# A Perceiver layer on one core: weight means in two GpSimd trees, an identity made on the core, another order of the first loads

## The chip, the cores and the metric

One core of a Trainium2 chip runs the kernel in one launch. The metric is device time in microseconds. The engines are called as the profile calls them: PE is TensorE (PEld its weight loads), DVE is VectorE, ACT is ScalarE, POOL is GpSimd, SP is SyncE, whose queue issues most of the DMAs.

## The reference

64 query tokens of width 128 attend to 6272 context rows of width 128, with 16 heads of 64, without a softmax, with unit-length queries and keys. A small attention with decay and an FFN with dequantised weights follow. All in float32:

```python
x = x + xattn(layernorm(x), ctx, ctx, ...)      # below
x = x + attn(layernorm(x), ...)                 # scores * causal * gamma**i, 16 heads of 8
x = x + 0.5 * (silu(layernorm(x) @ fc1 + b) @ fc2 + b)

# xattn
Qn, Kn, Vn = (layernorm(t) * g + b for t in (Q, K, V))
q, k, v = Qn @ wq, Kn @ wk, Vn @ wv              # split in 16 heads of 64
out = (l2norm(q) @ l2norm(k).T) @ v              # no softmax
x = Q + out @ wo + bo
return x + gelu(layernorm(x) @ w1 + b1) @ w2 + b2
```

## The kernel before

Since there is no softmax, the kernel sums G = z^T kn over the context, where z is the normalised context tile and kn its unit-length keys, and brings values, queries and output weights in afterwards. The 6272 rows are 49 tiles of 128. Tile 0 is done alone (the "lead", with tile 1 loaded beside it), the rest in 12 groups of four in a ring of three buffers.

**Before the loop.** SP issues the DMAs in a fixed order (lines 355 to 378): the constants with the identity and the columns (`cst_col`), the lead's two tiles, the rest of group 0, group 1, `wv`; it then waits for groups 0 and 1 and issues group 2 and all later weights. ACT's queue issues the two halves of `wk`. PE runs `WARM` products on zeros (L1057), then folds the layernorm gain and shift into `wk`: `fold` is a 128x128 matrix that DVE makes of identity and columns (L785 to L789), and PE multiplies it with both halves of `wk` (L1069). ACT and DVE split the result into a rounded high part and the rest (`wk_hi` L630, `wk_lo` L804). The lead's tiles go through bn_stats, deviation (ACT) and reciprocal (DVE); POOL makes z (L403), PE transposes it (L973), ACT and DVE split it in high and low (L558, L752), and `first_keys` multiplies.

**The loop, tile s (line 1106).** PE makes the keys with three products in each of two halves (L1012 to L1014), ACT squares them (L585), DVE sums by heads (L759), ACT takes roots (L594), DVE inverts and scales (L767, L775), ACT rounds kn (L570), POOL takes the rest kn_lo (L449), and PE adds three products per half to G (L1042, L1043, L1051). The first tiles and some late halves are added in full precision (L1025, L1038). Once per group POOL shifts and splits z (L409, L412, L418, L421), ACT and POOL make it (L578), and PE transposes both parts (L983). Each engine's order is written out by hand; semaphores connect them.

**On POOL, between the first splits of z and its loop**, stands a tree that gives the means of 13 weight blocks (8 of `wo`, 4 of `w2`, one of the last attention's output) over 128 columns: seven halving adds and a scaling (L435, L439, L442, `w_part` and `w_mean`). Behind it POOL's loop begins with tile 2; at tile 4 it makes `xq` (L510) from the scalars x_r that DVE gives (L835), and then shifts group 2's z (`z_shift`), for which ACT's `make_z` waits.

**After the loop.** POOL takes the means out of the weights (`centre`, L522), sums the residual terms (`x_raw`, L533), and does the decay table (`weight_extra` 4 to 7, up to `decay_heads` L487) and the dequantised FFN weights (0 to 3). DVE centres rows (`centre_rows`, L900). PE's helpers are `turned` (L1129, adds rows against the identity, transposed), `product` (L1134, two products of 64 weight columns each into two halves of the partitions), `variance`, and `hold_clock` (L1139, products on zeros). The last layernorm's variance is one product with all 128 weight columns, its moving side repeated twice (L1247); behind it PE does the offsets of the last hidden layer (L1134 with `fc_d`) and four `hold_clock` products. Its scaled input is hatT (DVE L954).

Of the kernel before, what the change touches and what calls it, by code (L numbers as in the profile page):

```python
# [27 lines left out]
P = 128  # L28
# [23 lines left out]
WARM = 8  # L52
# [9 lines left out]
C_ID, C_CAUSAL, C_HEAD, C_GRP = 0, 128, 192, 196  # L62
CCW = 200
# [8 lines left out]
def build_kernel(nc, x, ctx_rows, wq, wk, wv, wo, w1, w2, wqT, wkT, wvT, woT, fc1, fc2, cols_consts, rows,  # L72
                 chunk_select, bias_rows, out):
    ctx = ExitStack()
    with ctx:
# [3 lines left out]
        def sem(name):  # L79
            return ctx.enter_context(nc.semaphore(name))  # L80


        cst_col = sb("cst_col", [P, CCW + CW])
        cst = cst_col[:, 0:CCW]
        col = cst_col[:, CCW:CCW + CW]
# [10 lines left out]
        ident = cst[:, C_ID:C_ID + P]  # L96
# [4 lines left out]
        one_zero = sb("one_zero", [P, 2])  # L101
        z_lo = sb("z_lo", [P, RING, GROUP, D], F32R)
# [17 lines left out]
        fold_d = sb("fold_d", [P, 2])  # L120
# [114 lines left out]

        fold_ready = sem("fold_ready")
        wkf_ready = sem("wkf_ready")
# [26 lines left out]
        one_zero_ready = sem("one_zero_ready")  # L264
        eps_ready = sem("eps_ready")
# [88 lines left out]
        def _(sp):  # L354
            sp.dma_start(cst_col[:, :], cols_consts).then_inc(in_small, 16)
            sp.dma_start(ctx_s[:, LEAD, 0:2, :], ctx_v[:, 0:2, :]).then_inc(ctx_in[LEAD], 16)
            sp.dma_start(ctx_s[:, 0, 1:GROUP, :], ctx_v[:, 2:1 + GROUP, :]).then_inc(ctx_in[0], 16)
            sp.dma_start(ctx_s[:, 1, :, :], ctx_v[:, 1 + GROUP:1 + 2 * GROUP, :]).then_inc(ctx_in[1], 16)
# [10 lines left out]
            sp.dma_start(sel[:, :], chunk_select).then_inc(in_tail_w, 16)  # L369
            sp.dma_start(biasT[:, :], bias_rows).then_inc(in_bias, 16)  # L370
# [17 lines left out]
        def _(pool):  # L388
            nc.gpsimd.memset(half_neg[:, :], -0.5).then_inc(pool_step, 1)
# [9 lines left out]
            def first_z(slot, places, group):  # L399

                pool.wait_ge(zc_ready, group + 2)
                for j in places:
                    nc.gpsimd.tensor_scalar(z[:, slot, j, :], ctx_s[:, slot, j, :], ln_r[:, slot, j:j + 1],  # L403
                                            ln_c[:, slot, j:j + 1], ALU.mult, ALU.add).then_inc(z_ready, 1)

            def z_shift(group, first=0):
# [4 lines left out]
                pool.wait_ge(mr_ready, group + 2)  # L411
# [12 lines left out]
            first_z(LEAD, range(2), -1)  # L424
# [27 lines left out]
            def weight_extra(j):  # L452
# [17 lines left out]
                elif j == 4:  # L470
                    pool.wait_ge(in_small, 16)
# [61 lines left out]
            nc.gpsimd.tensor_tensor(x_raw[:, :], x_rows[:, 0, :], x_rows[:, 1, :], ALU.add).then_inc(raw_ready, 1)  # L533
            centre(PAIRS, OUT_W).then_inc(w2_c_ready, 1)
# [5 lines left out]
        def _(act):  # L540
# [31 lines left out]
            def make_z(group, places):  # L572
                slot = group % RING
                act.wait_ge(zc_ready, group + 2)
# [149 lines left out]
        def _(dve):  # L724
# [15 lines left out]
            def lead_scalars():  # L740
# [67 lines left out]
            weight_low(0)  # L808
            rstd(0, 0, first=1)
            zT_low(2, 1, end=1)  # L810
# [497 lines left out]
```

## Time and profile before

| | us |
|---|---|
| three runs | 186.03, 186.24 (median), 188.59 |
| the profiled execution | 187.44 |
| its span in the trace | 185.6 |

The profiled execution is 1.84 us longer than its span, and 1.20 us above the median. In the trace's views each row has a start (us from the span's start), a duration, the engine, the line of the kernel, the operation and tiles; in brackets stands how long the engine had been idle and what released it.

### The profile page before, as it was taken

What the parts mean: (1) busy time and instruction counts of PE and PEld (TensorE: products, weight loads), DVE (VectorE), ACT (ScalarE), POOL (GpSimd) and SP (SyncE); (2) the same over time, 40 slices, a digit from 0 to 9 for tenths busy, and PEclk for the clock granted to TensorE, in tenths of its full rate; (3) what the DMA queues carried; (4) which work ended last, traced back from release to release, by engine and by line L of the source; (5) the groups of instructions that cost most, each with busy time, mean ns of one, the idle gap of its engine ahead of it and who ended that gap; (6) DMA issues with size and microseconds to landing.
All of it is one profiled execution on the core that took longest, in us unless ns stands there. A gap on an engine that the chain in (4) does not pass through costs nothing.

```text
span 185.6 us, 3301 instructions
## 1 busy us (share of the span) xinstructions
PE 178.7 (96%) x1000; PEld 133.4 (72%) x1000; DVE 162.3 (87%) x455; ACT 152.4 (82%) x395; POOL 152.6 (82%) x151
## 2 busy tenths in 40 slices
PE   7999997999999999999999999999999999999894
PEld 2455664768886788888888888788878788678663
DVE  1799979999989989999999999999999999954541
ACT  3466679998999999999999999999899888337241
POOL 2226988998979989999999999999988989898300
PEclk9999999999999999999999999999999999999969
DMA  5899402002002002020020100000000000000000
GB/s 157 292 301 348 153 0 57 5 0 57 2 0 60 2 2 57 0 60 0 0 57 0 50 10 4 0 0 0 0 4 2 0 2 0 0 5 4 0 4 7
DMA packets 5906, 7.88 MB, mean 42 GB/s; under 512 B 496, under 2 KB 3576, under 8 KB 5888
## 3 DMA queue, kind: packets, MB, share of 16 engines
q1 hardware_dynamic: 5520, 7.11, 12.6%
q10 hardware_dynamic: 368, 0.56, 0.9%
q8 instruction: 8, 0.13, 0.3%
q14 instruction: 10, 0.08, 0.2%
HBM read 7.63 MB, written 0.03 MB: 41 GB/s over the span
## 4 chain that ended last, share of the span: by engine, by line
PE 70%; POOL 10%; DVE 8%; ACT 7%; issue 2%; DMA 2%; POOLq 0%; ACTq 0%
PE ps L1012 9%; PE ps L1051 9%; PE ps L1014 9%; PE ps L1013 9%; PE ps L1043 9%; PE ps L1042 8%; PE ps L983 3%; PE ps L1134 3%; POOL kn_lo L449 3%; POOL z_lo L421 2%; ACT kn_hi L570 2%; DVE kn L775 2%; PE ps L1038 2%; DMA cst_col<-in_cols_consts 2%; DVE n L759 2%
## 5 line engine op out<-in xcount | busy, mean ns | idle before, releaser
L449 POOL TENSOR_TENSOR kn_lo<-kn,kn_hi 128x1024 fp32r<-128x1024 f32 (+1 forms) x45 | 103.5, 2310 | 6.0 <-ACT kn_hi L570 5.7
L775 DVE SCALAR_TENSOR_TENSOR kn<-rinv,ps 128x512 f32<-128x512 f32 x98 | 66.3, 677 | 1.7
L759 DVE TENSOR_REDUCE n<-k_sq 128x8 f32<-128x512 f32 x98 | 62.7, 679 | 3.0 <-ACT k_sq L585 2.5
L585 ACT ACTIVATE k_sq<-ps 128x512 f32<-128x512 f32 x98 | 53.8, 597 | 2.3 <-PE ps L1014 0.8
L570 ACT ACTIVATE kn_hi<-kn 128x512 fp32r<-128x512 f32 x86 | 54.1, 638 | 1.3 <-DVE kn L775 0.2
L1012 PE MATMUL ps<-wk_lo,zT_hi 128*128 128x512 f32 x96 | 40.4, 420 | 0.2 <-DVE zT_lo L752 0.2
L1014 PE MATMUL ps<-wk_hi,zT_hi 128*128 128x512 f32 x96 | 37.9, 395 | 0.0
L1013 PE MATMUL ps<-wk_hi,zT_lo 128*128 128x512 f32 x96 | 37.9, 394 | 0.0
L1042 PE MATMUL ps<-kn_hi,z_lo 128*128 128x512 f32 x86 | 35.7, 415 | 1.1 <-ACT kn_hi L570 1.1
L1043 PE MATMUL ps<-kn_hi,z_hi 128*128 128x512 f32 x86 | 33.9, 395 | 0.0
L1051 PE MATMUL ps<-kn_lo,z_hi 128*128 128x512 f32 x86 | 27.1, 395 | 0.0
L594 ACT ACTIVATE nrm<-n 128x8 f32<-128x8 f32 x98 | 20.8, 213 | 4.6 <-DVE n L759 4.6
L1012 PEld LDWEIGHTS ps<-wk_lo,zT_hi 128*128 128x128 f32 x96 | 18.0, 188 | 6.9 <-issue 2.4
L1042 PEld LDWEIGHTS ps<-kn_hi,z_lo 128*128 128x128 f32 x86 | 16.1, 188 | 7.1 <-issue 2.4
L1014 PEld LDWEIGHTS ps<-wk_hi,zT_hi 128*128 128x128 f32 x96 | 18.0, 188 | 4.4
L1013 PEld LDWEIGHTS ps<-wk_hi,zT_lo 128*128 128x128 f32 x96 | 18.1, 188 | 3.8 <-issue 0.4
L578 ACT ACTIVATE z<-ctx_s,ln_c,ln_r 128x128 f32<-128x128 f32 x42 | 18.5, 496 | 1.2 <-POOL ln_c L412 1.2
L1043 PEld LDWEIGHTS ps<-kn_hi,z_hi 128*128 128x128 f32 x86 | 16.2, 188 | 4.3 <-issue 1.0
L1051 PEld LDWEIGHTS ps<-kn_lo,z_hi 128*128 128x128 f32 x86 | 16.1, 188 | 3.8
L767 DVE RECIPROCAL rinv<-nrm 128x8 f32<-128x8 f32 x98 | 18.8, 192 | 0.0
L421 POOL TENSOR_TENSOR z_lo<-z,z_hi 128x512 fp32r<-128x512 f32 (+1 forms) x12 | 15.0, 1251 | 1.0
L727 DVE BATCH_NORM_STATS2 bn<-ctx_s 128x6 f32<-128x128 f32 x49 | 11.7, 250 | 0.2 <-DMA ctx_s<-in_ctx 0.2
(187 smaller groups left out, 186.1 us busy)
## 6 DMA issues: line engine op xcount, KB each, us to landing
ctx_s<-in_ctx SPq DMA_DIRECT2D x11, 256.0 KB, 2.8
row<-in_rows SPq DMA_DIRECT2D x1, 832.0 KB, 7.1
wk_s<-in_wk ACTq DMA_DIRECT2D x2, 256.0 KB, 4.0
wv_s<-in_wv SPq DMA_DIRECT2D x1, 512.0 KB, 5.7
wq_s<-in_wq SPq DMA_DIRECT2D x1, 512.0 KB, 4.1
out_w<-in_wo SPq DMA_DIRECT2D x1, 512.0 KB
fc_q<-in_fc SPq DMA_DIRECT2D x2, 256.0 KB, 4.9
out_w<-in_w SPq DMA_DIRECT2D x1, 256.0 KB
```

The costliest lines, as they stand in the source:

```text
L449: nc.gpsimd.tensor_tensor(kn_lo[:, buf, at:INNER], kn[:, buf, at:INNER], kn_hi[:, buf, at:INNER].bitcast(F32), ALU.subtract).then_inc(kn_l ...
L570: nc.scalar.activation(kn_hi[:, buf, c], kn[:, buf, c], ACT.Copy).then_inc(kn_hi_ready[half], 1)
L585: nc.scalar.activation(k_sq[:, buf, half * HALF:(half + 1) * HALF], k_ps[buf][:, half, :], ACT.Square).then_inc(sq_ready, 1)
L594: nc.scalar.activation(nrm[:, buf, half * HH:(half + 1) * HH], n2[:, buf, half * HH:(half + 1) * HH], ACT.Sqrt).then_inc(nrm_ready, 1)
L759: nc.vector.tensor_reduce(n2[:, buf, half * HH:(half + 1) * HH], heads(k_sq[:, sq, :])[:, half * HH:(half + 1) * HH, :], AX_X, ALU.add).th ...
L775: nc.vector.scalar_tensor_tensor(heads(kn[:, buf, :])[:, h, :], rinv[:, buf, h].unsqueeze(2).broadcast_to([P, HH, XD]), 1.0 / TINY, k_ps[k ...
L1012: mm(o, hi, wk_lo[:, c], start=True, stop=False)
L1013: mm(o, lo, wk_hi[:, c], start=False, stop=False)
L1014: mm(o, hi, wk_hi[:, c], start=False, stop=True).then_inc(k_ready, 1)
L1042: mm(o, z_lo[:, slot, place, :], kn_hi[:, buf, c], start=False, stop=False)
L1043: mm(o, z_hi[:, slot, place, :], kn_hi[:, buf, c], start=False, stop=False)
L1051: last = mm(o, z_hi[:, slot, place, :], kn_lo[:, buf, c], start=False, stop=False)
```

## The change

The identity isn't loaded but made by POOL (a memset and an `affine_select`), and the loads come in another order. `fold` is made by POOL and ACT. The lead's z is transposed without its shift of one, which is added on the way out of PSUM. The tree over 13 weight blocks becomes one over 8 at the old place and one over 5 behind `x_raw`. `turned` and the last variance work in blocks of 64 weight columns. `hold_clock` gets two more places and one product less at the old one; one product on zeros is added at the start.

The start value and the DMAs of SP:

```diff
-WARM = 8
+WARM = 9
...
-            sp.dma_start(cst_col[:, :], cols_consts).then_inc(in_small, 16)
             sp.dma_start(ctx_s[:, LEAD, 0:2, :], ctx_v[:, 0:2, :]).then_inc(ctx_in[LEAD], 16)
+            sp.dma_start(col[:, :], cols).then_inc(in_small, 16)
             sp.dma_start(ctx_s[:, 0, 1:GROUP, :], ctx_v[:, 2:1 + GROUP, :]).then_inc(ctx_in[0], 16)
+            sp.wait_ge(ctx_in[LEAD], 16)
...
+            sp.dma_start(cst[:, :], consts).then_inc(in_tail_w, 16)
```

POOL, at the start and in the tree:

```diff
+            nc.gpsimd.memset(ones_sq[:, :], 1.0).then_inc(eye_step, 1)
+            pool.wait_ge(eye_step, 1)
+            nc.gpsimd.affine_select(ident, ones_sq[:, :], [[-1, P]], ALU.is_equal, 0.0, base=0,
+                                    channel_multiplier=1).then_inc(eye_ready, 1)
...
-            first_z(LEAD, range(2), -1)
+            pool.wait_ge(in_small, 16)
+            nc.gpsimd.tensor_scalar(fold_d[:, :], col[:, 1:2], col[:, 0:1], 1.0 / D, ALU.subtract,
+                                    ALU.mult).then_inc(fold_d_ready, 1)
+            pool.wait_ge(eye_ready, 1)
+            nc.gpsimd.tensor_scalar(ident_r[:, :], ident, 1.0, 0.0, ALU.mult, ALU.add).then_inc(ident_ready, 1)
+            for j in range(2):
+                pool.wait_ge(x_hat_ready, j + 1)
+                nc.gpsimd.tensor_scalar(z[:, LEAD, j, :], x_hat[:, j, :], 1.0, 1.0, ALU.mult, ALU.add).then_inc(z_ready, 1)
...
-            pool.wait_ge(in_tail_w, 16 * 7)
-            nc.gpsimd.tensor_tensor(w_part[:, :, 0:64], out_w[:, :, 0:64], out_w[:, :, 64:D], ALU.add).then_inc(w_part_ready, 1)
-            for step in range(1, 7):
-                n, at = D >> (step + 1), D - (D >> (step - 1))
-                pool.wait_ge(w_part_ready, step)
-                nc.gpsimd.tensor_tensor(w_part[:, :, at + 2 * n:at + 3 * n], w_part[:, :, at:at + n],
-                                        w_part[:, :, at + n:at + 2 * n], ALU.add).then_inc(w_part_ready, 1)
-            pool.wait_ge(w_part_ready, 7)
-            nc.gpsimd.tensor_scalar(w_mean[:, :], w_part[:, :, D - 2], 1.0 / D, 0.0, ALU.mult, ALU.add).then_inc(w_mean_ready, 1)
+            def weight_means(first, end, steps):
+
+                w, part = slice(first, end), w_part[:, first:end, :]
+                nc.gpsimd.tensor_tensor(part[:, :, 0:64], out_w[:, w, 0:64], out_w[:, w, 64:D], ALU.add).then_inc(w_part_ready, 1)
+                for step in range(1, 7):
+                    n, at = D >> (step + 1), D - (D >> (step - 1))
+                    pool.wait_ge(w_part_ready, steps + step)
+                    nc.gpsimd.tensor_tensor(part[:, :, at + 2 * n:at + 3 * n], part[:, :, at:at + n],
+                                            part[:, :, at + n:at + 2 * n], ALU.add).then_inc(w_part_ready, 1)
+                pool.wait_ge(w_part_ready, steps + 7)
+                nc.gpsimd.tensor_scalar(w_mean[:, w], part[:, :, D - 2], 1.0 / D, 0.0, ALU.mult, ALU.add).then_inc(w_mean_ready, 1)
+
+            pool.wait_ge(in_tail_w, 16 * 8)
+            weight_means(0, PAIRS, 0)
...
+            weight_means(PAIRS, OUT_W, 7)
+            pool.wait_ge(w_mean_ready, 2)
```

ACT, before the loop:

```diff
+            def lead_high(j, bank):
+
+                act.wait_ge(zT_ready, j + 1)
+                act.wait_ge(one_zero_ready, 1)
+                nc.scalar.activation(zT_hi[:, 2, j * P:(j + 1) * P], ps[:, bank, j * P:(j + 1) * P], ACT.Identity,
+                                     bias=one_zero[:, 0:1], scale=1.0).then_inc(hi_ready, 1)
+
+            act.wait_ge(in_small, 16)
+            act.wait_ge(eye_ready, 1)
+            act.wait_ge(fold_d_ready, 1)
+            nc.scalar.activation(fold[:, :], ident, ACT.Identity, bias=fold_d[:, :], scale=col[:, 0:1]).then_inc(fold_ready, 1)
             group_std(LEAD, -1, end=2)
             weight_high(0)
-            zT_high(2, 1, end=1)
+            lead_high(0, 6)
             group_std(0, 0, first=1)
             weight_high(1)
-            zT_high(2, 2, first=1, end=2, bank=7)
+            lead_high(1, 7)
```

DVE, before the loop:

```diff
+            def lead_hats():
 
                 dve.wait_ge(r_ready, 1)
-                nc.vector.tensor_tensor(ln_mr[:, LEAD, 0:2], mv[:, LEAD, 0:2, 0], ln_r[:, LEAD, 0:2],
-                                        ALU.mult).then_inc(mr_ready, 1)
-                dve.wait_ge(mr_ready, 1)
-                nc.vector.tensor_scalar(ln_c[:, LEAD, 0:2], ln_mr[:, LEAD, 0:2], -1.0, 1.0,
-                                        ALU.mult, ALU.add).then_inc(zc_ready, 1)
+                for j in range(2):
+                    nc.vector.tensor_scalar(x_hat[:, j, :], ctx_s[:, LEAD, j, :], mv[:, LEAD, j, 0:1], ln_r[:, LEAD, j:j + 1],
+                                            ALU.subtract, ALU.mult).then_inc(x_hat_ready, 1)
+
+            def lead_low(j, bank):
+
+                dve.wait_ge(hi_ready, j + 1)
+                c = slice(j * P, (j + 1) * P)
+                nc.vector.scalar_tensor_tensor(zT_lo[:, 2, c], ps[:, bank, c], 1.0, zT_hi[:, 2, c].bitcast(F32),
+                                               ALU.add, ALU.subtract).then_inc(lo_ready, 1)
...
-            dve.wait_ge(in_small, 16)
-            nc.vector.tensor_tensor(fold_d[:, 0:1], col[:, 1:2], col[:, 0:1], ALU.subtract).then_inc(fold_ready, 1)
-            dve.wait_ge(fold_ready, 1)
-            nc.vector.tensor_scalar(fold_d[:, 1:2], fold_d[:, 0:1], 1.0 / D, None, ALU.mult).then_inc(fold_ready, 1)
-            dve.wait_ge(fold_ready, 2)
-            nc.vector.tensor_scalar(fold[:, :], ident, col[:, 0:1], fold_d[:, 1:2], ALU.mult, ALU.add).then_inc(fold_ready, 1)
             dve.wait_ge(ctx_in[LEAD], 16)
             stats(LEAD, range(2))
             dve.wait_ge(bn_ready, 2)
             aggregate(LEAD, range(2))
-            nc.vector.tensor_copy(ident_r[:, :], ident).then_inc(ident_ready, 1)
             rstd(LEAD, -1, end=2)
-            lead_scalars()
+            lead_hats()
...
+            lead_low(0, 6)
             rstd(0, 0, first=1)
-            zT_low(2, 1, end=1)
             weight_low(1)
-            zT_low(2, 2, first=1, end=2, bank=7)
+            lead_low(1, 7)
```

PE, before the loop and after it:

```diff
+            def lead_transpose(j, bank):
+                pe.wait_ge(x_hat_ready, j + 1)
+                nc.tensor.transpose(ps[:, bank, j * P:(j + 1) * P], x_hat[:, j, :], ident).then_inc(zT_ready, 1)
+
+            def fold_keys(half):
+                pe.wait_ge(in_wk[half], 16)
+                mm(k_ps[1][:, half, :], fold[:, :], wk_s[:, half * HALF:(half + 1) * HALF], start=True,
+                   stop=True).then_inc(wkf_ready, 1)
...
-            pe.wait_ge(fold_ready, 3)
-            for half in range(2):
-                pe.wait_ge(in_wk[half], 16)
-                mm(k_ps[1][:, half, :], fold[:, :], wk_s[:, half * HALF:(half + 1) * HALF], start=True,
-                   stop=True).then_inc(wkf_ready, 1)
-            transposes(LEAD, 1, end=1)
-            transposes(LEAD, 2, first=1, end=2, bank=7)
-            first_keys(0)
-            first_keys(1)
+            pe.wait_ge(fold_ready, 1)
+            pe.wait_ge(eye_ready, 1)
+            fold_keys(0)
+            lead_transpose(0, 6)
+            fold_keys(1)
+            first_high(0)
+            lead_transpose(1, 7)
+            first_rest(0)
+            first_high(1)
+            first_rest(1)
...
-                mm(into, rows, ident[0:TOK, 0:TOK], start=start, stop=stop, skip_group_check=True)
+                for at in (0, TOK):
+                    mm(into[at:at + TOK, :], rows[:, at:at + TOK], ident[0:TOK, 0:TOK], start=start, stop=stop,
+                       skip_group_check=True)
...
+            hold_clock(3)
...
+            hold_clock(2)
             pe.wait_ge(ln_sq_ready, 3)
-            mm(var2T, ones_d[:, :], ln_sq[:, 2, :].unsqueeze(1).broadcast_to([P, 2, TOK]), start=False, stop=True,
-               skip_group_check=True).then_inc(var_ps, 1)
+            for scale in range(2):
+                last = product(var2T[:, scale * TOK:(scale + 1) * TOK], ones_d, ln_sq[:, 2, :], stop=True)
+            last.then_inc(var_ps, 1)
             pe.wait_ge(fc1_ready, 1)
             hidden_offset(fc1_d, 5)
-            hold_clock(4)
+            hold_clock(3)
```

The readers of the constants (the decay table on POOL, the query heads on DVE, the output products on PE) wait for eight loads of `in_tail_w` instead of seven or of `in_small`. `first_high` and `first_rest` are the three products of `first_keys`, taken apart. The three `hold_clock` products stand between the 32 products of `wo` into `rawT` and the wait for the second hatT; the two stand behind the last product into `rawT`, ahead of the wait for the last squares.

## Rows read from the trace of the kernel before

**Rows 1.** The page: the chain that ended last, by engine.

```profile
PE 70%; POOL 10%; DVE 8%; ACT 7%; issue 2%; DMA 2%; POOLq 0%; ACTq 0%
```

**Rows 2.** Timeline: PE's transposes once per group, tiles 4, 8, 20 and 24.

```profile
19.37 0.86 PE L983 MATMUL ps<-ident_r,z_hi 128*128 128x128 f32 x4
...
34.27 0.51 PE L983 MATMUL ps<-ident_r,z_hi 128*128 128x128 f32 x4 [0.17 <-POOL z_lo L421]
...
73.05 0.46 PE L983 MATMUL ps<-ident_r,z_hi 128*128 128x128 f32 x4
...
84.92 0.46 PE L983 MATMUL ps<-ident_r,z_hi 128*128 128x128 f32 x4
```

**Rows 3.** Chain of waits through POOL's tree: start, duration, what.

```profile
19.79 1.96 POOL w_part L435
...
24.52 0.24 POOL w_part L439
...
25.36 0.78 POOL xq L510
```

**Rows 4.** Timeline behind the tree: DVE's x_r and ACT's next z.

```profile
23.61 0.15 DVE L835 RECIPROCAL x_r<-x_std 64x2 f32<-64x2 f32 x1
...
26.62 0.88 ACT L578 ACTIVATE z<-ctx_s,ln_c,ln_r 128x128 f32<-128x128 f32 x2 [1.24 <-POOL ln_c L412]
```

**Rows 5.** DMA issues: tile, queue, count, size, median us to landing.

```profile
ctx_s<-in_ctx SPq DMA_DIRECT2D x1, 128.0 KB, 3.9
cst_col<-in_cols_consts SPq DMA_DIRECT2D x1, 104.5 KB, 3.4
...
xs<-in_x ACTq DMA_DIRECT2D x1, 32.0 KB, 4.7
```

**Rows 6.** Timeline of the start, 0 to 9 us.

```profile
1.25 3.60 PE L1057 MATMUL ps<-zeros 128*128 128x512 bf16 x8 [1.25 <-DVE zeros L782]
...
4.12 0.16 DVE L785 TENSOR_TENSOR fold_d<-cst_col 128x1 f32<-128x1 f32 x1 [2.92 <-DMA cst_col<-in_cols_consts]
...
4.90 0.50 PEld L1069 LDWEIGHTS ps<-wk_s,fold 128*128 128x128 f32 x2 [0.96 <-DVE fold L789]
...
7.01 0.60 ACT L630 ACTIVATE wk_hi<-ps 128x512 fp32r<-128x512 f32 x1 [0.83 <-PE ps L1069]
...
8.03 0.28 ACT L558 ACTIVATE zT_hi<-ps 128x128 fp32r<-128x128 f32 x1 [0.42 <-PE ps L973]
```

**Rows 7.** Chain of waits at the end: start, duration, what.

```profile
170.26 0.36 PE ps L1129 x2
170.62 0.64 PE ps L1134 x16
...
171.82 0.36 PE ps L1134 x4
...
178.31 0.80 PE ps L1247 x2
179.11 1.05 PE ps L1134 x16
180.16 0.97 PE ps L1139 x4
```

**Rows 8.** Stretch 178 to 179 us: length, busy PE, PEld, DVE, ACT, POOL, granted clock, DMA, GB/s.

```profile
178.00:179.00 1.00, 0.90 (x6) 0.52 (x4) 0.00 (x0) 0.22 (x1) 0.00 (x0) 0.50 0.00 0
```

**Rows 9.** Timeline of the end, POOL and DVE.

```profile
160.68 2.04 POOL L522 TENSOR_TENSOR out_c<-out_w,w_mean 128x512 f32<-128x512 f32 x2
...
161.99 0.80 DVE L900 TENSOR_SCALAR centred<-xl_bo,c_mv 64x128 f32<-64x128 f32 x1
...
167.34 0.26 DVE L900 TENSOR_SCALAR centred<-x_b,c_mv 64x128 f32<-64x128 f32 x1
...
168.82 0.61 POOL L487 TENSOR_TENSOR decay_heads<-decay,cst_col 128x256 f32<-128x256 f32 x1
...
173.95 0.48 DVE L935 SCALAR_TENSOR_TENSOR q_heads<-ps,cst_col,decay_heads 128x256 f32<-128x256 f32 x1 [0.52 <-PE ps L1134]
...
180.04 0.28 DVE L954 SCALAR_TENSOR_TENSOR hatT<-ps,fc_gain,t_r 128x64 f32<-128x64 f32 x1
```

More of the change, by code:

```diff
@@ L59 @@
 RW = 1664
-C_ID, C_CAUSAL, C_HEAD, C_GRP = 0, 128, 192, 196
-CCW = 200
+C_CAUSAL, C_HEAD, C_GRP = 0, 64, 68
+CCW = 72
 SLOTS = 8
@@ L69, with build_kernel @@
 WHOLE_UNTIL = TILES - 4
-def build_kernel(nc, x, ctx_rows, wq, wk, wv, wo, w1, w2, wqT, wkT, wvT, woT, fc1, fc2, cols_consts, rows,
+def build_kernel(nc, x, ctx_rows, wq, wk, wv, wo, w1, w2, wqT, wkT, wvT, woT, fc1, fc2, cols, consts, rows,
                  chunk_select, bias_rows, out):
@@ L80, in sem @@
             return ctx.enter_context(nc.semaphore(name))
-        cst_col = sb("cst_col", [P, CCW + CW])
-        cst = cst_col[:, 0:CCW]
-        col = cst_col[:, CCW:CCW + CW]
+        cst = sb("cst", [P, CCW])
+        col = sb("col", [P, CW])
+        ones_sq = sb("ones_sq", [P, P])
+        ident_s = sb("ident", [P, P])
         row = sb("row", [P, RW])
@@ L101, in build_kernel @@
         one_zero = sb("one_zero", [P, 2])
+        x_hat = sb("x_hat", [P, 2, D])
         z_lo = sb("z_lo", [P, RING, GROUP, D], F32R)
@@ L118, in build_kernel @@
         kn_lo = sb("kn_lo", [P, KN, INNER], F32R)
-        fold_d = sb("fold_d", [P, 2])
+        fold_d = sb("fold_d", [P, 1])
         fold = sb("fold", [P, P])
@@ L234, in build_kernel @@
         g_added = sem("g_added")
+        fold_d_ready = sem("fold_d_ready")
         fold_ready = sem("fold_ready")
+        x_hat_ready = sem("x_hat_ready")
         wkf_ready = sem("wkf_ready")
@@ L264, in build_kernel @@
         one_zero_ready = sem("one_zero_ready")
+        eye_step = sem("eye_step")
+        eye_ready = sem("eye_ready")
         eps_ready = sem("eps_ready")
@@ L399, in first_z @@
             def first_z(slot, places, group):
-                pool.wait_ge(zc_ready, group + 2)
+                pool.wait_ge(zc_ready, group + 1)
                 for j in places:
@@ L410, in z_shift @@
                                         ALU.mult).then_inc(mr_ready, 1)
-                pool.wait_ge(mr_ready, group + 2)
+                pool.wait_ge(mr_ready, group + 1)
                 nc.gpsimd.tensor_tensor(ln_c[:, slot, first:GROUP], one_zero[:, 0:1].broadcast_to([P, GROUP - first]),
@@ L573, in make_z @@
                 slot = group % RING
-                act.wait_ge(zc_ready, group + 2)
+                act.wait_ge(zc_ready, group + 1)
                 if group >= RING:
@@ L933, in _ @@
             dve.wait_ge(decay_ready, 1)
+            dve.wait_ge(in_tail_w, 16 * 8)
             dve.wait_ge(qkv_ps, 1)
@@ L984, in transposes_split, with first_high, first_rest @@
                 last.then_inc(zT_ready, 1)
-            def first_keys(half):
-                c = slice(half * HALF, (half + 1) * HALF)
-                o = k_ps[0][:, half, :]
-                hi, lo = zT_hi[:, 2, 0:P], zT_lo[:, 2, 0:P]
+            def lead_transpose(j, bank):
[5 more added lines that the diff above has]
+                   stop=True).then_inc(wkf_ready, 1)
+            def first_high(half):
                 pe.wait_ge(hi_ready, 1)
                 pe.wait_ge(wk_hi_ready, half + 1)
-                mm(o, hi, wk_hi[:, c], start=True, stop=False)
+                mm(k_ps[0][:, half, :], zT_hi[:, 2, 0:P], wk_hi[:, half * HALF:(half + 1) * HALF], start=True, stop=False)
+            def first_rest(half):
+                c = slice(half * HALF, (half + 1) * HALF)
                 pe.wait_ge(wk_lo_ready, half + 1)
-                mm(o, hi, wk_lo[:, c], start=False, stop=False)
+                mm(k_ps[0][:, half, :], zT_hi[:, 2, 0:P], wk_lo[:, c], start=False, stop=False)
                 pe.wait_ge(lo_ready, 1)
-                mm(o, lo, wk_hi[:, c], start=False, stop=True).then_inc(k_ready, 1)
+                mm(k_ps[0][:, half, :], zT_lo[:, 2, 0:P], wk_hi[:, c], start=False, stop=True).then_inc(k_ready, 1)
             def keys(s, halves=(0, 1), set_no=None):
@@ L1294 @@
         "wkT": lay(np.asarray(L0_attn_Wk).T), "wvT": lay(np.asarray(L0_attn_Wv).T), "woT": lay(np.asarray(L0_attn_Wo).T.reshape(2, 2, ROWG, AD, D).transpose(2, 1, 0, 3, 4).reshape(P, D)),
-        "fc1": lay(L0_ffn_fc1_q), "fc2": lay(L0_ffn_fc2_q), "cols_consts": lay(np.concatenate([consts, cols], axis=1)), "rows": lay(rows),
+        "fc1": lay(L0_ffn_fc1_q), "fc2": lay(L0_ffn_fc2_q), "cols": lay(cols), "consts": consts, "rows": lay(rows),
         "chunk_select": chunk_select,
```

8 lines of the change are left out of this document (3 added, 5 removed).

## The prediction

> **What bounds the kernel now.** I read the page's chain first: 70% of the span lies on PE, 10% on POOL, 8% on DVE and 7% on ACT [rows 1]. So PE sets the pace, but not everywhere; the question is where. The second view is PE's transposes, one set per group of four tiles [rows 2]. In the steady part two sets start 11.87 us apart (73.05 and 84.92), and the reader should see no idle time ahead of them. From tile 4 to tile 8 it is 14.90 us (19.37 to 34.27), and ahead of the second PE sat idle for POOL's z_lo. The excess is 3.03 us; a part is work (an add in full precision, a query transpose), so at most 3.0 us are to be had there. The third view is the chain through that stretch: POOL is inside the tree of weight means from 19.79 until xq starts at 25.36, 5.57 us, with nothing between [rows 3]. Behind the tree POOL owes group 2's z scalars, and ACT, which works in its written order, sits idle 1.24 us for them until 26.62 [rows 4]. The last view is the tail, where everything waits for one small thing at a time; there the granted clock is 0.50, the lower level of 1.2 GHz, at 178 us [rows 8].
>
> **The tree, first part.** Its adds are proportional to their elements: 832 take 1.96 us and 26 take 0.24 [rows 3], so one element costs (1.96 - 0.24) / 806 = 2.13 ns. Seven steps over 13 blocks add 832 + 416 + ... + 13 = 1651 elements; over 8 blocks it is 1016. That saves 635 x 2.13 ns = 1.35 us, as many instructions remain as before. The tree then ends at 24.0; xq also needs x_r, which is there at 23.61 + 0.15 = 23.76, so that wait is just not late. ACT's idle time of 1.24 us is smaller than 1.35, so ACT gains all of its 1.24 and no more. I take 1.2 us for the path. It reaches the end if nothing else holds PE in its place up to 34.27, and behind that each engine has the same work at the same distances. The bounds are 1.35 above, and 0.4 below, if ACT or DVE, which are nearly full there too, become what is late next.
>
> **The tree, second part.** By the same arithmetic five blocks (635 elements) cost 5.57 - 1016 x 2.13 ns = 3.4 us, now behind x_raw. The whole queue behind it on POOL moves: the centring of w2, the decay table, four dequantising instructions. The nearest need is DVE's q_heads. decay_heads ends at 168.82 + 0.61 = 169.43 and would end at 172.8; q_heads starts at 173.95, released by PE [rows 9], and will want to start some 0.5 us earlier (below). So 0.6 us of cover are left, and I cost it at nothing. Bounds: nothing, and 1.6 us if five blocks cost what thirteen do (5.57 - 3.4 = 2.2, less the cover of 0.6).
>
> **The start.** Before, fold is ready for PE at 4.90 [rows 6]: cst_col landed 3.4 us after the first issue [rows 5]. Now the lead is the first load, and the columns lie behind it in the same queue. The lead (128 KB) should land as cst_col (104.5 KB) did plus a little, at 4.2 to 4.3; the columns are 4.5 KB in 128 pieces and I put them at 4.5. Their bounds: 4.1, and 5.9 if they take 4.7 us from their issue at 1.2, as the small xs did [rows 5]. Then POOL makes fold_d (0.2, as DVE's 0.16 [rows 6]) and ACT makes fold (0.44, half of its 0.88 for two tiles of that size [rows 4]), each with its hand-over of 0.05: 5.3, or 0.4 later than before. The ninth product on zeros does not bind: eight took 3.60, so nine end at 1.25 + 4.05 = 5.3 at the latest. The other new things on POOL (a memset, `affine_select`, ident_r, the two z) have no row; the nearest is the tree's first add, 1.96 us at 832 elements, thus about 0.3 us for 128 and surely under 2. POOL waits for the columns in any case, so the identity costs nothing.
>
> What PE wins back is order. Before, both halves of fold x wk precede the transpose, so that ACT's first high part of z starts at 8.03 after an idle time of 0.42 [rows 6]. Now the transpose stands between the halves, and ACT can go straight from wk_hi, which started at 7.01 and took 0.60, to it. With the first half of fold x wk 0.1 to 0.4 later, ACT is at z at 7.7 to 8.0 instead of 8.03. I take a gain of 0.1 us, with bounds of a gain of 0.4 (fold at 4.9) and a loss of 0.5 (columns at 5.9). SP's new wait for the lead delays group 1 by some 2 us at issue, wv and everything behind it by less; what SP does next waits for group 1 in any case. The constants now sit in the queue of the tail weights, wanted first by the tree at 19.8. I cost both at nothing; wv is read only behind the second tile's first keys, and it costs something only if it lands after them.
>
> **The tail's products.** Of the four places where rows are added against the identity, one is shown: two instructions of 128 weight columns take 0.36 us of PE, and the sixteen of 64 columns behind it 0.64, 0.04 each [rows 7]. Four instructions of 64 columns then cost 0.16, a gain of 0.20. At three of the four PE itself is the chain; at the fourth it waits for the squares anyhow, and I count 0.1. Sum 0.7 us, bounds 0 (if 64 rows against 64 columns behave like the wide ones) and 0.8. The three new `hold_clock` products lie in a gap ahead of the second hatT: nothing at the full clock, where they should take half of the 0.24 each of the old ones [rows 7]; up to 0.3 at the half one.
>
> **The last variance.** Before, at the half clock, PE spends 0.80 us on the variance, 1.05 on sixteen offset products and 0.97 on four `hold_clock` products, and only then takes the hidden layer: 2.82 us [rows 7]. Its input, hatT, was ready at 180.04 + 0.28 = 180.32 [rows 9], 2.01 us after the variance began, so the last 0.8 us are `hold_clock` alone. After, at the half clock: the two new `hold_clock` products (0.24 each) run 0.15 us into the path, eight variance products cost 8 x 0.066 = 0.53 (1.05 / 16 each), the offsets 1.05, three `hold_clock` 0.73, together 2.46: a gain of 0.36. At the full clock four variance products took 0.36 [rows 7], eight take 0.36 + 4 x 0.04 = 0.5 instead of 0.8, hatT is there after 0.5 + (2.01 - 0.80) = 1.7, and PE is free before that (0.3 + 0.64 + three times half of 0.24): a gain of 1.1. Which of the two holds depends on whether the clock stays up. Before it fell after a stretch of small products with gaps between them; the change fills one gap and shortens the work by little. I take the half clock, as the trace has it.
>
> **Sum.** 1.2 + 0.1 + 0.7 + 0.36 = 2.36 us. The profiled execution would go from 187.44 to 185.1; it stands 1.20 above the median of the three runs, and the median would go from 186.24 to 183.9.
>
> **Rivals.** *The clock stays at 2.4 GHz to the end*: 1.1 instead of 0.36, 183.1. For it: five more products on zeros ahead of where it fell. Against it: the products of the small attention remain as they are.
>
> *ACT or DVE take POOL's place behind the tree*: the first part is worth 0.4 instead of 1.2, 184.7. For it: all engines are near full in the loop, 7 and 8% of the chain lie on them [rows 1]. Against it: ACT was idle just there [rows 4].
>
> *POOL's late work gets in DVE's way.* DVE's centring of a row took 0.80 us while POOL was centring weights, and 0.26 with POOL on small things [rows 9]: it ended as POOL's pair did. Now the centring of w2, 1.2 us long, starts at 167.4, right where DVE centres the next two rows (167.34). If POOL comes first, DVE is 0.5 us late with the first layernorm's scaling: 184.4. Against it: DVE gains 0.2 us on POOL by the shorter products.
> The Trainium skill ("SBUF — State Buffer", "Who interferes with whom") says that a VectorE `tensor_scalar` that uses its second port pair and a GpSimd instruction shut each other out for a whole instruction, whoever came first winning. By that rule the late tree is a risk that the diff brings in, with the price just named; if the two don't meet, the rule changes nothing.
>
> *Slower than before: the columns land late.* They hang behind the lead in the queue, and POOL, ACT and PE hang on them in series. Each us beyond 4.5 costs about one us at the start. From 6.9 on it eats the 2.36 us, and at 7.4 the time is 186.8. For it: 128 pieces of 36 bytes are a form that no row shows. Against it: xs, small too and behind the 512 KB of wk, took 4.7 us [rows 5], and that gives 5.9.
>
> **How the numbers follow.** Chances: my forecast 0.50 (183.9), the clock stays up 0.24 (183.1), ACT or DVE 0.14 (184.7), DVE behind POOL 0.08 (184.4), late columns 0.04 (186.8). The likeliest gives 183.9. The good ends (1.35 + 0.4 + 0.8 + 1.1) make 3.65 us, 182.6; a start that loses 0.5 with a tree worth 0.4 and all else as forecast makes 185.3. I give 182.5 to 185.3. A change of 2%, 3.7 us, is about what a measurement of this kernel can tell from none. Faster by more than that needs all the good ends at once: 0.10. Slower by more than 2% has no case of its own: 0.01. Within it: 0.89.
>
> **What would show it.** Right: xq starts at about 24.0 and right behind x_r; ACT's wait for group 2's z is gone; PE's sets of tiles 4 and 8 lie 13.7 us apart instead of 14.90; decay_heads ends before q_heads is asked for; `turned` takes 0.16. Wrong: fold's product starts after 5.6; PE's sets still lie over 14.4 apart; DVE waits for decay_heads; a row centring of 0.8 us or more at 167; the variance's result takes as long in eight pieces as in two.

## The result and the profile after

| | median us (range, runs) | ratio to before [95%] |
|---|---|---|
| before, beside it | 186.28 (186.03 to 188.59, 4) | |
| after | 184.47 (184.40 to 184.59, 4) | 0.9894 [0.9854, 0.9935] |
| after, a second time (experiment 9) | 184.44 (184.37 to 184.90, 4) | 0.9900 [0.9878, 0.9921] |

The change takes 1.8 us, 1.0%. The forecast was 2.3 us less (183.9), in a range that holds 184.47. The profiled execution of after took 184.44 us, with a span of 182.7.

The chain by engine, on the page of after. POOL had 10% [rows 1] and now has 5%; DVE rose from 8% to 13%:

```profile
PE 68%; DVE 13%; ACT 8%; POOL 5%; DMA 2%; issue 2%; SPq 0%; ACTq 0%; POOLq 0%
```

PE's sets of transposes, timeline of after. Tile 4 to tile 8 is now 13.53 us in place of 14.90 [rows 2], and the later distance is unchanged (83.09 - 71.21 = 11.88 against 11.87), so what is won before tile 8 stays won:

```profile
18.90 0.86 PE L1018 MATMUL ps<-ident_r,z_hi 128*128 128x128 f32 x4
...
32.43 0.50 PE L1018 MATMUL ps<-ident_r,z_hi 128*128 128x128 f32 x4 [0.16 <-POOL z_lo L433]
...
71.21 0.46 PE L1018 MATMUL ps<-ident_r,z_hi 128*128 128x128 f32 x4
...
83.09 0.46 PE L1018 MATMUL ps<-ident_r,z_hi 128*128 128x128 f32 x4
```

The tree and what waited for it, timeline of after. From the tree's start to xq it is 23.47 - 19.27 = 4.20 us where it was 5.57 [rows 3]. ACT's z has no bracket: its idle time of 1.24 us [rows 4] is gone, and it starts 24.78 - 24.68 = 0.10 us after the start of the instruction ahead of it:

```profile
19.27 1.29 POOL L455 TENSOR_TENSOR w_part<-out_w 128x512 f32<-128x512 f32 x1
...
23.13 0.15 DVE L869 RECIPROCAL x_r<-x_std 64x2 f32<-64x2 f32 x1
...
23.29 0.21 POOL L462 TENSOR_SCALAR w_mean<-w_part 128x8 f32<-128x8 f32 x1
23.47 0.82 POOL L533 TENSOR_SCALAR xq<-xs,x_mv,x_r 64x128 f32<-64x128 f32 x1
...
24.68 0.22 ACT L619 ACTIVATE nrm<-n 128x8 f32<-128x8 f32 x1
24.78 0.89 ACT L603 ACTIVATE z<-ctx_s,ln_c,ln_r 128x128 f32<-128x128 f32 x2
```

In the kernel before, the instruction ahead of z was this one (timeline), and z followed at 26.62 [rows 4], 1.46 us from start to start:

```profile
25.16 0.22 ACT L594 ACTIVATE nrm<-n 128x8 f32<-128x8 f32 x1
```

The start, timeline of after. The columns landed at 4.69, fold was ready at 5.71, and PE had been idle 0.45 us. Before, the fold product stood at 4.90 and ACT's z at 8.03 [rows 6]:

```profile
4.79 0.31 POOL L437 TENSOR_SCALAR fold_d<-col 128x1 f32<-128x1 f32 x1 [2.58 <-DMA col<-in_cols]
...
5.22 0.49 ACT L668 ACTIVATE fold<-ident,fold_d,col 128x128 f32<-128x128 f32 x1 [2.01 <-POOL fold_d L437]
...
5.77 1.13 PE L1027 MATMUL ps<-wk_s,fold 128*128 128x512 f32 x2 [0.45 <-ACT fold L668]
...
7.43 0.36 ACT L662 ACTIVATE zT_hi<-ps,one_zero 128x128 fp32r<-128x128 f32 x1
```

The end of the chain of waits in after (start, duration, what). L1175 is `turned`, L1186 `hold_clock`, L1181 at 176.18 the variance. The chain leaves PE at 176.59 and goes through DVE: first reciprocal, hatT, second reciprocal, uT, x_uT, and only then the last products. The hidden layer isn't on it:

```profile
162.17 0.26 PE ps L1175 x4
...
171.06 0.43 PE ps L1186 x3
...
175.86 0.32 PE ps L1186 x2
176.18 0.41 PE ps L1181 x8
...
176.61 0.29 ACT t_std L721
...
177.50 0.28 DVE hatT L989
177.79 0.47 DVE t_r L941
...
178.28 0.24 DVE uT L992
...
178.82 0.43 PE ps L1305 x2
179.25 0.89 PE ps L1310 x8
```

### The profile page after: what moved, and what is told of

It reads as the page before. It is cut to its first block, busy times and chain, and to the rows that moved or that the text cites. A ratio compares the mean times of both kernels' runs of the same rounds, so it can differ in the third digit from the quotient of the medians.

```text
span 182.7 us, 3353 instructions
## 1 busy us (share of the span) xinstructions
PE 176.6 (97%) x1019; PEld 132.0 (72%) x1019; DVE 161.7 (88%) x451; ACT 152.7 (84%) x396; POOL 154.7 (85%) x163
## 4 chain that ended last, share of the span: by engine, by line
PE 68%; DVE 13%; ACT 8%; POOL 5%; DMA 2%; issue 2%; SPq 0%; ACTq 0%; POOLq 0%
PE ps L1056 9%; PE ps L1095 9%; PE ps L1058 9%; PE ps L1057 9%; PE ps L1087 9%; PE ps L1086 9%; PE ps L1018 3%; DVE kn L816 3%; DVE n L800 3%; PE ps L1181 3%; ACT kn_hi L595 3%; POOL kn_lo L472 3%; ACT k_sq L610 2%; DMA col<-in_cols 2%; PE ps L1082 2%
```

## The experiments

Each kernel was run beside the kernel before on the same chip; the first four share one chip, the next four a second, the last four a third. Besides the ratios I read two lengths from each trace: from PE's set of tile 4 to that of tile 8, and the tail, from PE's first product of 16 behind the loop to the start of y_out. At the full clock, the tail is 18.91 us before (experiment 1) and 18.66 us after.

**1. The kernel before, again.** No edit.

> The kernel before, unchanged, timed against itself. Its profiled execution of the first trace took 187.44 us, 1.2 over the median of 186.3, and had the granted clock at 0.50 from 177.6 to 181.0 us. Theory A (the profiled execution was the exception: the clock usually stays up in the tail, and the half-clock stretch costs the 1.2 us): the runs lie at 186.1 to 186.4 with a mean clock over 0.995, and those above 187 have a mean clock of about 0.99. Rival (the profiling itself costs about 1 us): the profiled execution is again 1 us over the timed ones, with no difference in the clock.

186.17 us (185.90 to 186.56, 12 runs), ratio 0.9991 [0.9976, 1.0006]. This is the run that corrects my reading. Its profiled execution took 186.14 us with the clock at 1.0 throughout; in the stretch 178 to 179 us where the forecast's trace had 0.50 [rows 8] it reads (columns as there):

```profile
178.00:179.00 1.00, 1.00 (x21) 0.86 (x20) 0.55 (x1) 0.85 (x2) 0.00 (x0) 1.00 0.08 16
```

The execution that the forecast was worked out from (187.44 us) was thus an exception: its tail was 19.70 us instead of 18.91, and its first sets of transposes were 0.55 us late (the four products of fold x wk took 2.98 us there and 2.35 here). The control's sets, timeline, 14.88 us apart:

```profile
18.82 0.86 PE L983 MATMUL ps<-ident_r,z_hi 128*128 128x128 f32 x4
...
33.70 0.51 PE L983 MATMUL ps<-ident_r,z_hi 128*128 128x128 f32 x4
```

And the end of its chain of waits:

```profile
163.45 0.36 PE ps L1129 x2
...
177.61 0.50 PE ps L1247 x2
...
178.13 0.29 ACT t_std L685
...
179.03 0.28 DVE hatT L954
179.31 0.47 DVE t_r L907
...
180.34 0.43 PE ps L1255 x2
```

From t_std to y_out it is 181.69 - 178.13 = 3.56 us, and 180.16 - 176.61 = 3.55 in after: behind the variance nothing was won.

**2. After, with the whole tree in front.**

```diff
-            weight_means(0, PAIRS, 0)
+            weight_means(0, OUT_W, 0)
...
-            weight_means(PAIRS, OUT_W, 7)
-            pool.wait_ge(w_mean_ready, 2)
```

> The changed kernel with all 13 blocks in one tree at the old place, so only the split is undone. Theory A (the POOL queue in front of the loop sets PE's progress up to tile 8, and the split is worth what it takes off POOL): 1.3 us slower than the changed kernel, 185.8, and the sets of transposes of tiles 4 and 8 are 14.9 us apart again instead of 13.5. Rival (ACT or DVE would have set the pace anyway): 0.4 us slower, 184.9, and the sets are under 14.2 apart.

185.91 us (12 runs), ratio 0.9968 [0.9943, 0.9994]. The sets are 14.93 us apart again, with the same start and tail as after:

```profile
18.76 0.86 PE L1016 MATMUL ps<-ident_r,z_hi 128*128 128x128 f32 x4
...
33.69 0.51 PE L1016 MATMUL ps<-ident_r,z_hi 128*128 128x128 f32 x4 [0.16 <-POOL z_lo L433]
```

The split is worth 185.91 - 184.47 = 1.44 us by the medians, 1.38 by the ratios to before (0.9968 against 0.9894), and 14.93 - 13.53 = 1.40 by the traces.

**3. Before, with the split tree alone.** `weight_means(0, PAIRS, 0)` at the old place, `weight_means(PAIRS, OUT_W, 7)` behind `x_raw`.

> The kernel before with nothing changed but the split of the tree. Theory A (the split is the main part of the gain): 1.3 us faster than before, 185.0. Rival (the start and the tail carry the gain): at most 0.5 us faster, 185.8. If the late tree gets in the way of the tail, DVE waits for decay_heads or the centring of rows takes over 0.5 us there, and the gain is smaller by the same.

185.02 us (184.90 to 185.32, 6 runs), ratio 0.9928 [0.9901, 0.9955]; sets 13.54 apart. That is 1.15 us below the control, while the sets gained 1.34; the tail grew from 18.91 to 19.01 (why: experiment 5).

**4. After, with the start of before** (loads, identity, fold, lead), the tail's edits kept.

> The changed kernel with the start of the kernel before: its loads, identity, fold and order of the first tiles; split tree and new tail are kept. Theory A (the new order at the start is worth the 0.47 us by which the set of tile 4 comes earlier in the changed kernel's trace): 0.5 us slower than the changed kernel, 184.9 to 185.0. Rival (the trace of the changed kernel had PE's clock up earlier by chance, and the order itself gives nothing, since its first product of fold starts 0.9 us later): no difference, 184.5.

184.66 us (184.43 to 184.87, 6 runs), ratio 0.9906 [0.9881, 0.9930]; sets 13.55 apart, tail 18.66. The new start is worth 0.2 us by the medians, less than the intervals of the two ratios, and not the 0.5 expected. PE's set of tile 4 stands at 18.82 to 19.37 in the four traces with the start of before, and at 18.76 to 18.98 in four traces with that of after (experiments 2, 5, 9 and after itself), with three more at 19.53 to 21.03 (experiments 6 to 8, see experiments 9 to 12); that the new order gains anything isn't shown. Against experiment 3, which has the wide products, the tail's edits are worth 0.36 us (tail 19.01 to 18.66).

**5. After, with `turned` and the last variance wide again.**

```diff
-                for at in (0, TOK):
-                    mm(into[at:at + TOK, :], rows[:, at:at + TOK], ident[0:TOK, 0:TOK], ...)
+                mm(into, rows, ident[0:TOK, 0:TOK], start=start, stop=stop, skip_group_check=True)
...
-            for scale in range(2):
-                last = product(var2T[:, scale * TOK:(scale + 1) * TOK], ones_d, ln_sq[:, 2, :], stop=True)
+            mm(var2T, ones_d[:, :], ln_sq[:, 2, :].unsqueeze(1).broadcast_to([P, 2, TOK]), ...)
```

> The changed kernel with `turned` and the last variance in one product of 128 weight columns again; holds, tree and start stay. Theory A (from the traces at the full clock: four narrow products of `turned` take 0.26 us against 0.36 for two wide ones, at three places on PE's chain, and the variance is no shorter in front of the second reciprocal): 0.3 to 0.4 us slower than the changed kernel, 184.8. Rival (the 0.2 per place and 0.3 for the variance of the prediction): 0.9 us slower, 185.4.

185.03 us (12 runs), ratio 0.9932 [0.9900, 0.9963]; tail 19.01 instead of 18.66. Each `turned` on the chain takes 0.36 instead of 0.26, at three places. The variance gives nothing: its two wide products behind the two `hold_clock` products take 0.39 us of the chain, the eight narrow ones of after 0.41. The rest is a wait that the wide form lets in. POOL and DVE, timeline of this kernel, and below it the same two instructions in after:

```profile
165.85 1.26 POOL L545 TENSOR_TENSOR out_c<-out_w,w_mean 128x640 f32<-128x640 f32 x1
165.87 1.32 DVE L934 TENSOR_SCALAR centred<-row,c_mv 64x128 f32<-64x128 f32 x1
```

```profile
165.56 0.28 DVE L934 TENSOR_SCALAR centred<-row,c_mv 64x128 f32<-64x128 f32 x1
...
165.64 1.31 POOL L545 TENSOR_TENSOR out_c<-out_w,w_mean 128x640 f32<-128x640 f32 x1
```

DVE's centring takes 1.32 us when POOL's began 0.02 us ahead of it, and 0.28 when DVE was ahead by 0.08. In the first case the reciprocal begins at 167.11, where POOL's instruction ends, though its input was there at 166.97. That is 0.14 us where after has 0.03, so 0.1 us is lost. Experiment 3 shows the same pair (165.63 and 165.65, 1.32 us). In all nine traces with the late tree and the narrow `turned`, DVE is ahead by 0.07 to 0.10 us and takes 0.27 or 0.28. So the rival of DVE behind POOL is real, and after escapes it by 0.08 us.

The Trainium skill ("SBUF — State Buffer", "Who interferes with whom") says that a VectorE `tensor_scalar` in a mode that uses the second port pair and a GpSimd instruction shut each other out for a whole instruction, whoever issued first going first. By that rule DVE waits POOL's instruction out, and these traces agree, with 1.32 against 0.28 us.

**6. After, without the new `hold_clock` places** (the old four at the old place).

> The changed kernel with hold_clock at the old place only, four products. Theory A (the clock mostly stays up without them, and the two new holds delay the last variance by 0.1 us): 0.0 to 0.1 us faster than the changed kernel, 184.4, with one run in some ten about 1 us longer at a mean clock near 0.99. Rival (the holds keep the clock up): most runs near 185.5, mean clock 0.99.

184.66 us (12 runs), ratio 0.9918 [0.9885, 0.9952]; tail 18.61 instead of 18.66, and the clock at 0.998 or above in all 12 runs. The median is lifted by three runs near 186.4 (experiments 9 to 12 come back to them); the other nine have 184.48. By the tail the holds cost 0.05 us. That they keep the clock up isn't shown. Without them the eight narrow products of the variance take 0.48 us of the chain, and two wide ones 0.50 (experiment 1):

```profile
176.65 0.48 PE ps L1181 x8
```

**7. After, with no tree in front.** Leaves out the means of the eight `wo` blocks (a memset of zeros stands for them).

> The changed kernel without the tree over the eight blocks of wo: their means are set to zero, so the centring takes nothing from them and the result is that of uncentred weights; the rest is as it was. Theory A (in the changed kernel ACT and DVE have taken POOL's place behind the tree: its chain goes through DVE and ACT from 14 to 28 us): at most 0.3 us faster than the changed kernel, 184.2 or more, and the sets of tiles 4 and 8 stay 13.3 us apart or more. Rival (POOL still sets the pace): the 4.2 us of POOL bring another 1.0 us or more, 183.4 or less.

184.57 us (12 runs), ratio 0.9921 [0.9882, 0.9961]. PE's sets, timeline:

```profile
20.96 0.86 PE L1018 MATMUL ps<-ident_r,z_hi 128*128 128x128 f32 x4
...
34.48 0.51 PE L1018 MATMUL ps<-ident_r,z_hi 128*128 128x128 f32 x4 [0.15 <-POOL z_lo L433]
```

The profiled execution is one of four near 186.5 (the other eight have a median of 184.51); its start is 2.1 us late, and what follows has the distances of after. 13.52 us, as in after, with 4.2 us of POOL's work gone. POOL now waits 4.04 us for DVE's x_r, and ACT's z still starts 0.10 us after the instruction ahead of it, as in after (timeline):

```profile
25.43 0.82 POOL L533 TENSOR_SCALAR xq<-xs,x_mv,x_r 64x128 f32<-64x128 f32 x1 [4.04 <-DVE x_r L869]
...
26.72 0.22 ACT L619 ACTIVATE nrm<-n 128x8 f32<-128x8 f32 x1
26.82 0.88 ACT L603 ACTIVATE z<-ctx_s,ln_c,ln_r 128x128 f32<-128x128 f32 x2
```

So the tree that is left in front costs nothing, and no more than the 1.36 us of ACT's wait (1.46 - 0.10) was to be had there. In after the chain from 18.8 to 27.8 us lies on DVE and ACT (kn, n, k_sq, kn_hi, z), where before it lay on POOL [rows 3]: DVE and ACT did take POOL's place, but only at the very end of the gain: the split takes 1.37 us off POOL, and the wait of ACT that it could take away was 1.36.

**8. After, with the product of x_uT behind the hidden layer's.**

```diff
-            pe.wait_ge(u_ready, 2)
-            mm(y_ps, x3_uT[:, :], ident, start=True, stop=False, skip_group_check=True)
             pe.wait_ge(fc2_ready, 1)
...
+            pe.wait_ge(u_ready, 2)
+            mm(y_ps, x3_uT[:, :], ident, start=False, stop=True, skip_group_check=True).then_inc(y4_ready, 1)
```

> The changed kernel with the last product of the residual (x3_uT against the identity) behind the eight products of h2 instead of ahead of them. In the changed kernel's trace the residual's product waits until 178.82 for DVE's second reciprocal, uT and x3_uT, while the first half of h2 is there at 178.6. Theory A (the second reciprocal's chain is what ends last): the h2 products start 0.6 us earlier and fill the wait, 0.3 to 0.5 us faster than the changed kernel, 184.0 to 184.2. Rival (the path over the hidden layer ends last): no change, 184.5.

184.66 us (12 runs), ratio 0.9924 [0.9891, 0.9957]; 184.43 without the four runs near 186.4. The tail is 18.58 instead of 18.66. The gain is 0.08 us by the tail and not the 0.3 to 0.5 expected; the medians don't show it. End of its chain: with DVE's way off the path, ACT's load of a function table takes its place (L709, 1.28 us), 0.1 us shorter:

```profile
178.70 0.28 ACT t_std L721
...
178.99 1.28 ACT L709
...
180.49 0.23 ACT h L755
...
180.85 1.06 PE ps L1308 x8
```

**9 to 12. After again, and three edits to the start.** In experiments 5 to 8 some runs stood near 186.4 (1, 3, 4 and 4 of 12; one more of experiment 5, 187.43, had a mean clock of 0.991). In the profiled one of experiment 7 the products behind the late fold are slow, 2.07 us for two where after took 1.13 (timeline):

```profile
5.33 0.49 ACT L668 ACTIVATE fold<-ident,fold_d,col 128x128 f32<-128x128 f32 x1 [2.12 <-POOL fold_d L437]
...
5.88 2.07 PE L1027 MATMUL ps<-wk_s,fold 128*128 128x512 f32 x2 [0.54 <-ACT fold L668]
...
7.96 1.91 PE L1027 MATMUL ps<-wk_s,fold 128*128 128x512 f32 x2
```

PE's set of tile 4 is 2.1 us later there (20.96 against 18.90), which is the whole difference. The question was whether fold's lateness makes it.

```diff
# fold_d on DVE, behind aggregate(LEAD), instead of POOL
+            dve.wait_ge(in_small, 16)
+            nc.vector.tensor_scalar(fold_d[:, :], col[:, 1:2], col[:, 0:1], 1.0 / D, ALU.subtract,
+                                    ALU.mult).then_inc(fold_d_ready, 1)
# ten products on zeros
-WARM = 9
+WARM = 10
```

The kernel after, unchanged:

> The changed kernel itself, unchanged, in five more rounds. Question: do its times fall into the two groups (about 184.4 and about 186.4 us) that three of the variants with the new start showed in 1 to 4 of 12 runs? Theory A (late fold: PE stands idle 0.35 to 0.7 us between the products on zeros and the first fold product, which then sometimes run at 1.03 us a product in place of 0.5): median 184.5, and 1 to 4 of 12 runs near 186.4. Rival B (the second group belongs to what those variants changed in the tail): 12 runs between 184.3 and 184.9.

fold_d on DVE:

> One edit to the changed kernel: fold_d is made by DVE, behind the lead's aggregate, in place of POOL. POOL's instruction took 0.31 us and DVE's on the same column 0.16, so fold should be there 0.1 to 0.25 us earlier and PE's first fold product start at 5.5 to 5.65 in place of 5.77. Theory A: median 184.2 to 184.4, and fewer runs near 186.4 (0 to 2 of 12). Rival C (DVE's lead chain is what the start waits for, so that its 0.16 us come on top there): median 184.5 to 184.7, set of tile 4 at 18.9 or later.

Ten products on zeros:

> One edit to the changed kernel: ten products on zeros in place of nine. Nine end at about 5.3; the tenth takes 0.22 us (full clock) or 0.43 (half), so it ends between 5.5 and 5.75, just ahead of fold, and PE's idle time before the first fold product shrinks from 0.45 us to 0 to 0.25. Theory A: no run near 186.4, median 184.4 to 184.5. Rival D (the two groups hang on something else than PE's idle time there): still 1 to 4 of 12 runs near 186.4.

Both:

> Both edits together, fold_d on DVE and ten products on zeros, meant as the version that beats both kernels. Theory A: PE goes from zeros to fold with under 0.1 us idle, first fold product at 5.5 to 5.75, no run near 186.4, median 184.2 to 184.4. If the tenth product binds (it ends after fold), the first fold product starts at 5.75 and the gain of the earlier fold is lost: 184.4 to 184.5. Rival D as for ten products alone: 1 to 4 of 12 runs near 186.4.

| | median us | runs | ratio to before [95%] | fold product | set of tile 4 |
|---|---|---|---|---|---|
| after | 184.44 | 4 | 0.9900 [0.9878, 0.9921] | 5.47 | 18.82 |
| fold_d on DVE | 184.31 | 4 | 0.9887 [0.9866, 0.9909] | 5.41 | 18.56 |
| ten products | 184.49 | 4 | 0.9897 [0.9877, 0.9918] | 5.61 | 18.75 |
| both | 184.30 | 6 | 0.9899 [0.9874, 0.9923] | 5.49 | 18.63 |

No run of the 18 on this chip came near 186.4, in the unchanged kernel either, so these kernels don't tell theory A from its rivals. Timeline of the start with fold_d on DVE:

```profile
4.53 0.21 DVE L827 TENSOR_SCALAR fold_d<-col 128x1 f32<-128x1 f32 x1
4.86 0.49 ACT L665 ACTIVATE fold<-ident,fold_d,col 128x128 f32<-128x128 f32 x1 [1.67 <-DVE fold_d L827]
...
5.41 1.13 PE L1027 MATMUL ps<-wk_s,fold 128*128 128x512 f32 x2
```

DVE needs 0.21 us where POOL took 0.31. PE's set of tile 4 comes 0.26 us earlier than in the control's trace, but only 0.06 of that is the earlier fold product; the other 0.20 is the pace of its two products, 1.13 us here and 1.33 in the control. The rival that DVE's lead chain would pay for it falls. By the medians it is 0.13 us, less than the spread of either kernel's runs; as a better kernel it isn't shown. The tenth product did nothing (184.49), though the idle time that it was to fill was still 0.50 us there: its ten products took 3.80 us in that trace, less than nine took in after (4.02), as the last of them already ran faster (the shortest took 0.38 us, in after 0.61). Nine took 3.71 in experiment 2, so this changes from one execution to the next, and one more product need not end later.

## Why the forecast was right, and where it was off

The main mechanism was right: the time comes from POOL's tree in front, and nothing on the other side appeared. The forecast was 0.6 us too low, through two terms of the tail. Start and tail together made 1.16 of its 2.36 us, and the runs give them 0.25 (the tail alone) to 0.45. Two of its signs of being wrong came: fold's product starts after 5.6, and the variance takes as long in eight pieces as in two.

- **The split: 1.2 forecast, 1.35 to 1.44 measured.** The arithmetic of the tree (1.35 us saved, 1.37 measured from its start to xq) held. "ACT gains all of its 1.24 and no more" was right in kind and short by 0.12. The idle time is counted from the end of the instruction ahead, but ACT's next one starts before that end where nothing holds it (0.10 us after a start, with 0.22 us of duration), so the wait from start to start was 1.46 - 0.10 = 1.36. Experiment 7 shows that this was the limit. That it all but equals the 1.37 saved on POOL is chance. "All the same distances behind it" held (11.88 us).
- **The late tree: 3.4 us hidden at no cost, in the main right.** It took 162.17 to 165.56, 3.4 us. Timeline of after, decay_heads ends 0.94 us before q_heads starts:

```profile
170.40 0.61 POOL L510 TENSOR_TENSOR decay_heads<-decay,cst 128x256 f32<-128x256 f32 x1
...
171.95 0.48 DVE L970 SCALAR_TENSOR_TENSOR q_heads<-ps,col,decay_heads 128x256 f32<-128x256 f32 x1 [0.55 <-PE ps L1181]
```

  The rival of DVE behind POOL (chance 0.08, priced at 0.5 us) did not come in after. Where the two meet it costs 0.1 us (experiments 3 and 5), since most of DVE's additional 1.04 us lies in its wait for ACT's t_std (0.85 us in after).
- **The start: 0.1 forecast, 0 to 0.2 measured.** Its steps missed in size and cancelled. I put the columns at 4.5 and fold at 5.3; they came at 4.69 and 5.71, since POOL needed 0.31 and not 0.2 for one column, ACT 0.49 and not 0.44, and the two hand-overs ahead of them 0.10 and 0.12 and not 0.05. The fold product at 5.77 is behind the 5.6 that I named as wrong. Yet ACT's high part of z started at 7.43, earlier than my 7.7 to 8.0, because the transpose now stands between the halves. In the control of before it started at 7.45 with the fold product at 4.68: what was 1.1 us late at fold is even there, and nothing more. How much of that is PE's order, and how much the pace of the products (1.13 us for the first two here, 2.35 for four in the control), wasn't told apart. The columns do head the chain of waits in after: behind them come fold_d, fold and, since ACT takes fold first, the lead's deviation (ln_std at 5.62, though DVE's mv was there at 4.64); what that order costs wasn't tested. But they landed only 0.2 us later than I put them, so the slower rival didn't come:

```profile
1.23 3.46 DMA col<-in_cols
```

- **`turned`: 0.7 forecast, 0.3 measured.** The step that failed is "four instructions of 64 columns then cost 0.16". They take 0.26, so a place gives 0.10 and not 0.20. The 0.04 was the pace within sixteen equal instructions, 0.64 / 16, and a group of four doesn't reach it. The same rows held such a group, 0.36 us at 171.82 up to its hand-over to ACT [rows 7], and the forecast used it only for the variance. And at the second place PE waits for ACT's squares: 0 and not 0.1 (0.40 before, 0.39 after, from the end of the product into rawT to the variance).
- **The last variance and holds: 0.36 forecast, -0.05 measured.** Two errors. First, the forecast took the half clock from one profiled execution and applied the difference to a median of runs at the full clock; the control shows that it had no place there. Second, the 1.1 us of the rival "the clock stays up" set eight products at the full clock (0.5) against 0.80 for two at the half one: that is the clock's price, not the edit's. At the full clock the two forms take the same: 0.50 us in two and 0.48 in eight without holds ahead (experiments 1 and 6), 0.39 in two and 0.41 in eight behind holds (experiment 5 and after). From the squares' end to t_std it is 0.57 before and 0.61 after, since the holds are still running when the squares are ready, and what follows is DVE's chain, which the edit doesn't touch. The clock did stay up, in both kernels, and gave the rival nothing.

Sum, with the start at its forecast 0.1, which isn't shown: 1.37 + 0.1 + 0.3 - 0.05 = 1.7 us, against 1.8 by the medians. The tail alone: 3 x 0.10 - 0.05 = 0.25, and 18.91 - 18.66 = 0.25.

## What to carry to other kernels

Before a term is taken from a stretch at a lower granted clock, look whether the median's executions have it: here its time (187.44 against a median of 186.24) said that the profiled execution was not typical, and two terms of the forecast hung on it. When a helper engine's work is shortened, the gain ends where the engine that waits for it has no wait left, and that wait is counted from start to start and compared with an unhindered pair; to take out more of the helper's work (here another 4.2 us) gives nothing. A price per instruction from a run of sixteen isn't the price of four that stand alone. Two forms of an operation are compared with the same neighbours: products ahead of the variance changed its time by some 0.1 us, its form by 0.02.

## What the runs showed of the hardware

- **A margin of 0.1 us decides a wait of 1 us.** Which of DVE's 64x128 centring and POOL's 128x640 subtraction starts first makes DVE's take 0.28 or 1.32 us.
- **The same start at several speeds.** On the second chip 12 of the 48 runs with the new start ended some 2 us later than the rest (186.30 to 186.78); in the two of them that have a profile, fold's first two products take 2.07 us instead of 1.13, and the next two 1.9 instead of 1.02, though the granted clock in the records reads 1.00 at the start of both kinds. There are steps between: 1.33 in the trace of experiment 9, and 1.84 in that of experiment 6, whose run took 184.99. On the first chip none of 12 runs with the new start was 2 us late, on the third none of 18. None of the runs with the start of before was, either, though its four products of fold x wk took 1.98 to 2.98 us in four traces; its runs above 187 us show a mean clock of 0.991 or 0.982. What decides it stays open: fold began 0.11 us later in the slow one shown than in after, but a trace of experiment 2 with 0.62 us of idle time ahead of fold was not slow.
- **POOL's small operations.** In after, one column of 128 took 0.31 us (fold_d), a 128x128 copy 0.29, the `affine_select` of 128x128 0.29: one element per partition was no cheaper than 128. The tree's adds do grow, to 1.29 us at 512 elements.
